# First input load ahead of the constants, one transpose for all expert weights, and output normalisation inside the last W2 loop of a transformer block with a dense mixture of experts

**Trace summary.** How to read it: one execution, slowest core, us unless ns; L and a number is a source line. 1 busy time by engine, 2 the same in 40 slices (tenths; PEclk the granted TensorE clock), 3 DMA queues, 4 the chain that set the end, 5 groups by cost and what they waited for, 6 DMA issues and landing times.

```text
span 3276.2 us, 40089 instructions; the slowest of 8 cores (3256.2 to 3276.2 us)
## 1 busy us (share of the span) xinstructions
PE 2773.1 (85%) x11536; PEld 1409.9 (43%) x18304; DVE 954.0 (29%) x1670; ACT 983.9 (30%) x1989; POOL 64.7 (2%) x78
## 2 busy tenths in 40 slices
PE   1768888898888664899999999991799999999990
PEld 0435554222222232455555555550355555555550
DVE  4454333555565477111001100113111001100113
ACT  0001656666666487211221122111211221122111
POOL 0000000000000000000000000000000000000000
PEclk9988555555555676999999999995899999999995
DMA  5121000000000443543644464346443643464332
GB/s 128 29 39 27 1 1 1 1 1 1 1 1 1 89 153 120 120 66 59 103 78 63 66 103 78 57 73 128 103 66 63 103 78 57 73 103 78 52 52 90
DMA packets 92893, 205.06 MB, mean 63 GB/s; under 512 B 4248, under 2 KB 12568, under 8 KB 92704
## 3 DMA queue, kind: packets, MB, share of 16 engines
q0 software_dynamic: 75952, 142.64, 28.5%
q1 hardware_dynamic: 16752, 59.85, 5.8%
HBM read 319.96 MB, written 25.17 MB: 105 GB/s over the span
## 4 chain that ended last, share of the span: by engine, by line
PE 80%; DMA 8%; DVE 5%; DVEq 2%; issue 2%; ACT 2%; ACTq 0%; SPq 0%
PE pb L964 27%; PE pb L998 27%; PE pb L483 11%; PE pb L449 9%; PE pb L328 3%; DMA x0t<-x 2%; PE pb L376 2%; DVE recf_s L511 2%; DMA x1r<-xuscr 1%; DMA xuscr<-x1t 1%; DMA y<-outb 1%; DMA xuscr<-ut 1%; ACT slabs L457 1%; PE pb L533 1%; DVE outb L926 1%
## 5 line engine op out<-in xcount | busy, mean ns | idle before, releaser
L964 PE MATMUL pb<-Trz,fsl 128*128 128x512 bf16 x4096 | 902.5, 383 | 0.0
L998 PE MATMUL pb<-fsl,hidT 128*128 128x512 bf16 x4096 | 886.7, 379 | 0.0
L972 ACT ACTIVATE hidT<-pb,b_s 128x512 bf16<-128x512 f32 x512 | 323.6, 683 | 1377.5 <-PE pb L964 1375.0
L457 ACT ACTIVATE slabs<-pb,alibi_s 128x512 bf16<-128x512 f32 (+2 forms) x896 | 449.4, 552 | 507.3 <-PE pb L449 507.3
L964 PEld LDWEIGHTS pb<-Trz,fsl 128*128 128x128 bf16 x4096 | 396.6, 97 | 164.5 <-issue 7.0
L998 PEld LDWEIGHTS pb<-fsl,hidT 128*128 128x128 bf16 x4096 | 395.8, 97 | 161.0
L483 PE MATMUL pb<-slabs,vgD 128*65 128x512 bf16 (+2 forms) x836 | 348.5, 512 | 53.8 <-DVE slabs L465 53.7
L1009 DVE SCALAR_TENSOR_TENSOR accA<-pb,wS,accA 128x512 f32<-128x512 f32 x64 | 48.1, 751 | 1114.7 <-PE pb L998 1114.7
L449 PE MATMUL pb<-qT,kT 64*128 64x512 bf16 (+2 forms) x896 | 320.2, 472 | 50.7 <-ACT slabs L457 38.8
L957 PEld LDWEIGHTS <-fsl 128*128 128x128 bf16 x2048 | 202.1, 99 | 251.6 <-issue 15.7
L991 PEld LDWEIGHTS <-hidT 128*128 128x128 bf16 x2048 | 200.4, 98 | 242.3 <-issue 0.8
(11 more groups left out here) (109 smaller groups left out, 1169.0 us busy)
## 6 DMA issues: line engine op xcount, KB each, us to landing
fsl<-W POOLq DMA_DIRECT2D x64, 2048.0 KB, 16.8
xpp<-x SPq DMA_DIRECT2D x8, 1024.0 KB, 6.6
x0t<-x SPq DMA_DIRECT2D x16, 512.0 KB, 3.8
xuscr<-x1t SPq DMA_DIRECT2D x16, 512.0 KB, 3.2
xuscr<-ut SPq DMA_DIRECT2D x16, 512.0 KB, 2.8
x1r<-xuscr SPq DMA_DIRECT2D x8, 1024.0 KB, 6.7
y<-outb SPq DMA_DIRECT2D x8, 1024.0 KB, 4.6
accA<-xuscr SPq DMA_DIRECT2D x8, 512.0 KB, 3.6
```

The source lines that it names most:

```text
L457: e.activation(slab, sb[:, 0:qw], AF.Exp, bias=bias, scale=0.125),
L964: tw=tw: e.matmul(b[:, 0:tw], lw, rhs, start=(cc == 0), stop=(cc == CCH - 1)),
L972: e.activation(dst, b[:, 0:tw], AF.Gelu, bias=b1_s[:, e_ * FCH + fc: e_ * FCH + fc + 1], scale=1.0),
L998: e.matmul(b[:, 0:512], lw, rhs, start=(fc == 0), stop=(fc == FCH - 1)),
```

**Old kernel.**

| what | value |
|---|---|
| median of 3 runs | 3280.68 us (3273.94 to 3659.12) |
| the profiled execution's own time | 3277.7 us |
| its span on the slowest core | 3276.2 us |
| TensorE matmul busy, whole span | 2773.1 us (85%) |
| TensorE busy, 2225 to 2295 us | 0.00 of 70 us |
| TensorE busy, 3202 to 3276 us | 0.10 of 74 us |
| TensorE busy, 3140 to 3202 us | 62.00 of 62 us |
| accumulator reload (`accA<-xuscr`), issue to landing | 3.6 us, median of 8 |
| `ident_s` load (32 KB), issue to landing | 1.8 us |

**Reference program.**

```python
def _layernorm(x, axis=-1, eps=1e-5): ...
# B, T, C = 8, 2048, 1024; 16 heads of 64; E = 8 experts, HF = 2048, top 2
x = L0_attn_x
x = x + _layernorm(attn(_layernorm(x), Wq, Wk, Wv, Wo))   # causal, softmax, ALiBi
u = _layernorm(x)
z = _layernorm(u) * ln_g + ln_b
probs = softmax(z @ rW + rb)
w = top-2 of probs, others 0, divided by their sum
hid = gelu(einsum('bth,ehf->btef', z, W1) + b1)
outs = einsum('btef,efh->bteh', hid, W2) + b2
y = u + sum(outs * w[..., None], over the experts)
return x + _layernorm(y)
```

**Patch.** It does three things. The first load of x is issued ahead of the seven constant loads, whose order also changes. The 16 transposes and 16 ScalarE copies of the router weights become one transpose and one copy into `wtscr`, ahead of the experts, and each chunk's 8 rows are brought to partitions 0 to 7 of `wT_s` by a transfer on the sync queue, which the b2 matmul waits for. `emit_final` is called for two chunks at a time after every second chunk of the last expert's W2 loop, where it was called for all eight after the loop.

```diff
+        wtscr = es.enter_context(nc.sbuf_tensor("wtscr", [128, 128], BF16))
...
-        for dst, src in ((lgb_s, lgb), (b1_s, b1r), (rbc_s, rbc), (alibi_s, alibi_in),
-                         (masks_s, masks_in), (ident_s, ident_in), (bcon_s, bcon_in)):
+        S.add("sync", lambda e: e.dma_start(
+            out=xpp[:, 0:2048].rearrange("p (two q) -> p two q", two=2),
+            in_=x_in[0:256, :].rearrange("(two p) c -> p two c", p=128)), inc=sSD, amt=16)
+        SD_X0 = sSD.n
+        for dst, src in ((ident_s, ident_in), (bcon_s, bcon_in), (lgb_s, lgb), (b1_s, b1r),
+                         (rbc_s, rbc), (alibi_s, alibi_in), (masks_s, masks_in)):
...
-            if tc % 2 == 0:
+            if tc == 0:
+                p0_sd[0] = SD_X0
+            elif tc % 2 == 0:
...
+        bidw = ("pt", 0)
+        W8 = TC * 8
+        te_wt = S.add("tensor", lambda e: e.transpose(
+            PT[0][0:W8, 0:128], wbf_t[:, 0:W8], ident_s[:, :]),
+            waits=[(sDVE, w_done_dve[TC - 1]), (sTE, P3_TE)] + bank_w(bidw), inc=sTE)
+        wr[bidw] = (sTE, te_wt)
+        a_wt = S.add("scalar", lambda e: e.copy(wtscr[0:W8, 0:128], PT[0][0:W8, 0:128]),
+                     waits=[(sTE, te_wt)], inc=sACT)
+        rd[bidw] = (sACT, a_wt)
+        wt_sd = {}
...
-            bidw = ("pt", 0)
-            wb = wbf_t[:, (tc % 16) * 8:(tc % 16) * 8 + 8]
-            te_wt = S.add("tensor", lambda e, wb=wb: e.transpose(
-                PT[0][0:8, 0:128], wb, ident_s[:, :]),
-                waits=[(sDVE, w_done_dve[tc]), (sTE, P3_TE)] + bank_w(bidw), inc=sTE)
-            wr[bidw] = (sTE, te_wt)
-            a_wt = S.add("scalar", lambda e, tc=tc: e.copy(
-                wT_s[0:8, tc * 128:(tc + 1) * 128], PT[0][0:8, 0:128]),
-                waits=[(sTE, te_wt)], inc=sACT)
-            rd[bidw] = (sACT, a_wt)
+            wt_sd[tc] = S.add("sync", lambda e, tc=tc: e.dma_start(
+                out=wT_s[0:8, tc * 128:(tc + 1) * 128], in_=wtscr[tc * 8:tc * 8 + 8, 0:128]),
+                waits=[(sACT, a_wt)], inc=sSD, amt=16)
             b2_bids = [("pb", 4), ("pb", 5)]
             S.add("tensor", lambda e, tc=tc: e.ldweights(wT_s[0:8, tc * 128:(tc + 1) * 128]),
-                  waits=[(sACT, a_wt), (sGD, GD_SMALL)] +
+                  waits=[(sSD, wt_sd[tc]), (sGD, GD_SMALL)] +
                         bank_w(b2_bids[0]) + bank_w(b2_bids[1]))
...
-                    if e_ == E - 1:
-                        final_stt[(th, t8)] = d_st
+                    if e_ == E - 1 and t8 % 2 == 1:
+                        emit_final(th, t8 - 1)
+                        emit_final(th, t8)
                 ffn_w_load(nth, ne, 1, 1)
                 ffn_w_load(nth, ne, 2, 0)
-                if e_ == E - 1:
-                    for i in range(THC):
-                        emit_final(th, i)
```

More of the change, by code:

```diff
@@ L826, in build_core_program @@
         acc_reload_sd = {}
-        final_stt = {}
         acc_b2d = {}
@@ L905, in fstat @@
                 return e.bn_aggr(stF[:, so + 12:so + 14], stF[:, so:so + 12])
-            d_fs = S.add("vector", fstat,
-                         waits=[(sDVE, final_stt.get((th, i), 0))], inc=sDVE)
+            d_fs = S.add("vector", fstat, inc=sDVE)
             def frsq(e, so=so):
```

**Predicted.** The prediction took TensorE to be waiting for others where the change acts, with serial chains of store, x1r load and arithmetic; 48 + 43 + 20 + 5 = 116 us off 3277 gives about 3160 us, range 3138 to 3200.

**Outcome.** New time over old: 0.968, so faster.

The changed kernel took 3179.94 us (median, lowest 3175.93) where the kernel before took 3280.84 us: ratio 0.968, 95% interval 0.965 to 0.972. It is faster by 3.2%. The forecast was 3160 us, range 3138 to 3200, so the direction was right and the gain, about 101 us, came out some 15 us short of the forecast sum of 116 us.

What follows compares the result with a forecast made beforehand.

Steps and rivals of the forecast that it cites:

- The tail: After the second half's last W2 loop: pair chains move inside it, some 26 of 74 us remain, gain 48 us.
- The middle: After the first half's W2: first b2 matmul waits about 32 us instead of 84; 52 less 9 gives 43 us.
- The set-aside of 9 us: In the middle: 9 us given back because an x1r load can take up to about 22 us beside weight loads.
- The short waits: Before b2 matmuls: fifteen wT waits of 1.7 us would give 25 us, counted as 20 us.
- The discount: Short waits counted as 20, not 25 us, since reload and wT load must fit into two W1 blocks' 7 us.
- The start: First x load moves ahead of 23 us of constants; 12.37 us under weight loads may fall to about 7, gain 5 us.
- The way to a slower time: Reload plus wT load take 20 us a chunk, stalling TensorE about 13 us sixteen times, 208 us, ending near 3370 us.

**Why the prediction was right, and where its terms were off.**

**Main cause.** The gain is the serial chain of store, load and arithmetic per pair of chunks, which was taken from behind TensorE's work and put beside it. With that move alone the mean span of a core fell by 67.8 us (cores 2 to 7; the kernel took 3224.85 us, 3196.82 us at its fastest); with the single transpose of the router weights alone by 27.4 us (3253.17 us); with all three parts by 98.9 us (3179.94 us). TensorE's own work stayed at about 2770 us. The prediction named this cause, and the measured 3179.94 us lies within its range of 3138 to 3200 us, 20 us above the likeliest case, 3160 us.

**The tail, forecast 48 us: right, with a cost not counted.** The reasoning was that a pair takes TensorE 13.9 us and its chain 18.6 us, so about 26 us remain behind the last W2 loop. Measured were 23.0 us, where 71.9 us had been, 48.9 us less. But the last W2 loop grew by 6.9 us in the second half and 8.0 us in the first. The prediction saw that the chain is slower than TensorE, and drew from this only what is left at the end, not that VectorE, which works in program order, carries the lag back to TensorE through the accumulation of products. The rows show VectorE in the first half's last W2 loop of the changed kernel (start, duration, in brackets the idle time before and its releaser). L935 belongs to the normalisation and reads `x1r`, the residual loaded for it; L1021 is the accumulation:

```profile
2195.04 1.28 DVE L935 SCALAR_TENSOR_TENSOR outb<-accA,stF,x1r 128x1024 f32<-128x1024 f32 x1 [5.96 <-DMA x1r<-xuscr]
...
2203.30 0.75 DVE L1021 SCALAR_TENSOR_TENSOR accB<-pb,wS,accB 128x512 f32<-128x512 f32 x1
```

TensorE in the same stretch (L1007 is W2):

```profile
2185.91 13.99 PE L1007 MATMUL pb<-fsl,hidT 128*128 128x512 bf16 x64 [1.54 <-DVE accA L1021]
2204.22 16.93 PE L1007 MATMUL pb<-fsl,hidT 128*128 128x512 bf16 x64 [4.32 <-DVE accB L1021]
```

The window of its last 64 matmuls (stretch, its length, then busy time and instructions of PE, PEld, DVE, ACT, POOL, granted clock, DMA share, GB/s):

```profile
2204.20:2221.20 17.00, 16.93 (x64) 8.21 (x96) 8.90 (x13) 1.99 (x8) 0.00 (x0) 0.82 0.34 105
```

VectorE waits for the x1r load, the accumulation stands behind that wait, TensorE has no free bank, and after the 4.32 us wait the next 64 matmuls take 16.93 us, at a mean granted clock of 0.82, where an undisturbed group takes 13.8 us. Net of the longer loop the tail gave 42 us. With the move of the normalisation alone the two loops grew by 8.2 and 7.1 us, so this cost belongs to the move.

**The middle, forecast 43 us: mechanism right, size too large.** The b2 matmul was expected to wait for the small transfer, behind the last store and a reload, about 32 us after W2; it came 43.5 us after it, where 77.8 us had been. Less the 8.0 us of the longer loop, the gain was 26 us, 17 us short of the forecast. Three things make up the 17 us. The 8.0 us of the loop had been put at nothing. The forecast started from 84 us, which is the stretch on the slowest core; the mean of all cores was 77.8 us, 6 us less. And the b2 matmul came 11.5 us later than the 32 us, where 9 us had been set aside for transfers beside weight loads, 2.5 us more.

The set-aside of 9 us came near the truth partly by luck, since it rested on an `x1r` load of up to 22 us. These 22 us are VectorE's wait, which covers most of the store ahead of the load as well; the load itself took 15.52 us. Chain of waits in the kernel before:

```profile
2228.87 7.73 DMA y<-outb
2236.66 15.52 DMA x1r<-xuscr
```

In the changed kernel the last pair's load and store took 11.95 and 11.59 us against about 6.6 and 4.2 us for the pair before it, some 13 us more together. When the two weight loads at the half's end were held back until its last store had landed, the load and store took 7.14 and 4.35 us, which shows the contention; the kernel's time stayed, at 3178.24 us, because the reloads and small transfers after them were stretched in turn. The Trainium skill, page "DMA: Bandwidth & Descriptors", section "Issuing engines are not separate DMA queues", says that transfers of the sync and GpSimd engines run on the same 16 engines and interleave; these transfers agree, with 11.95 us for the sync engine's load beside GpSimd's weight loads and 7.14 us without them. With the second half's small transfers issued in the first half (3170.8 us), the stretch from W2 to the next W2 loop shortened by only 5 us, since the GELUs behind the last pair, and then the addition behind the reload, held TensorE instead.

**The short waits, forecast 20 us: too small.** They were priced at 1.7 us each, less a discount for the transfers. Measured were 12.6 us in the first half and 18.7 us in the second. The discount was nearly needless: with the single transpose alone the gains were 15 and 18 us. TensorE no longer waited behind each pair of blocks, though in the first half it still waited for the small transfer one to three times per core, up to 4.5 us each. The price was too low because TensorE slowed down after the waits, and because each of the 15 transposes that are gone took 0.22 us. TensorE in the second half's first W1 loop before the change:

```profile
2311.32 7.08 PE L964 MATMUL pb<-Trz,fsl 128*128 128x512 bf16 x32
2318.34 0.22 PE L844 MATMUL pt<-ident_s,wbf_t 128*8 128x128 bf16 x1
2320.23 0.60 PE L858 MATMUL pb<-b_s,wT_s 8*128 8x512 bf16 x2 [1.68 <-ACT wT_s L848]
2320.80 8.77 PE L964 MATMUL pb<-Trz,fsl 128*128 128x512 bf16 x32
```

About every second group of 32 matmuls took 8.6 to 8.8 us in place of 7.08. The windows of the two kernels show why (columns as above, the third from the end is the granted clock). Before:

```profile
2311.00:2321.00 10.00, 8.32 (x38) 4.13 (x55) 1.38 (x2) 2.66 (x5) 0.00 (x0) 0.99 0.42 138
2321.00:2332.00 11.00, 9.32 (x36) 4.34 (x52) 1.38 (x2) 2.66 (x5) 0.00 (x0) 0.85 0.44 143
```

After:

```profile
2282.00:2320.00 38.00, 38.00 (x172) 19.50 (x258) 6.87 (x10) 12.72 (x21) 0.88 (x1) 1.00 0.63 130
```

The granted clock averaged 0.85 of full speed over one group after a wait of 1.68 us, so TensorE was at its lower level for part of it; without the waits it stayed at 1.00, the upper level, from 2282 to 2320 us, and the groups of 32 took 7.08 us. A wait here cost 1.7 us and, about every second time, another 1.7 us of slower matmuls.

**The start, forecast 5 us: about half of it came, and none is left at the first W1 matmul.** Transposes were rightly said to need the constants and the second x load to come after them. The first projection matmul came 2.4 us earlier (mean of the cores 103.2 to 100.8 us; 100.2 to 100.8 in the three kernels with the new order, 102.1 to 103.8 in the three without), not 5, since the second x load landed at 43.4 us and chunk 2 had been begun at 44.8 us before. By the first W1 matmul the kernel was 1.5 us later than before. That is within the scatter of this stage: with the move of the normalisation alone, which changes nothing there, it took 4.5 us longer. One cost was not in the sum at all: the single transpose stands ahead of the first W1 block in TensorE's order and waits for the last chunk's router weights, which the W1 matmuls do not need. TensorE of the changed kernel:

```profile
1304.57 0.27 PE L840 MATMUL pt<-ident_s,wbf_t 128*128 128x128 bf16 x1 [4.37 <-DVE wbf_t L807]
```

Those 4.37 us stand on TensorE's path in the run with the single transpose alone too (4.4 us).

**The way to a slower time** was that reload and small transfer take 20 us a chunk. In the middle they took 5.70 and 1.77 us, at the start of the experts 7.06 and 6.64 us beside a weight load, and with the weight loads held back 10.95 and 5.28 us at one chunk, 16 us. So the length was not far off, but it came only where a weight load was in flight, not sixteen times. In the changed kernel it stopped TensorE at the first chunk of the second half and one to three times per core in the first half, as here at the sixth chunk:

```profile
1364.26 1.03 PE L868 MATMUL pb<-b_s,wT_s 8*128 8x512 bf16 x2 [2.71 <-DMA wT_s<-wtscr]
```

**Sum.** Tail 42, middle 26, short waits 31, start -1.5 (within its scatter): 98 us by the stages, where 48, 43, 20 and 5 had been forecast. Two terms too high by 23 us and the start by 6.5 us, one too low by 11 us. That the total missed by less than its terms did is partly luck.

**What to carry to other kernels.**

When serial work is moved beside a faster engine, compare its period with that engine's (18.6 against 13.9 us here) and follow the lag through every queue in program order: it shows up at the end, and also inside the loop, as full buffers. When a small transfer takes the place of a copy, its price is set by its place in a serial queue: 1.8 us by itself, but TensorE stood 34.9 us until it had passed the last store and a reload. Moving it out of the way gained only 5 us there, so ask for the wait that ends next before counting on a wait's whole length. A repeated short wait of TensorE costs the wait and the slower matmuls after it, so read the durations of the groups between the waits as well.

**What the runs showed of the hardware.**

Stops of TensorE of only 1.7 us, one after each pair of W1 blocks, lowered the granted clock: 0.85 averaged over one group, 8.77 us in place of 7.08 us for 32 matmuls, in about every second group. One stop of 4.32 us was followed by a mean granted clock of 0.82 over 17 us, in which 64 matmuls took 16.93 us in place of 13.8.

In the rows read here a transfer of 2 KB took 1.77 to 1.81 us with no large load beside it and 5.28 to 6.64 us beside a weight load of 2 MB. The Trainium skill, page "DMA: Bandwidth & Descriptors", section "Anatomy of one DMA — SWDGE (gpsimd) path", gives a fixed cost of about 2.0 us whatever the size, for transfers issued by GpSimd; the quiet figure here, issued by the sync engine, is close to it.

Moving loads of 2 MB out of the way of one transfer (11.95 to 7.14 us) lengthened later ones (a reload to 10.95 us, the 2 KB behind it to 5.28 us) and left the time where it was.
